# DLRM tower on one core: first layer in five K-blocks with four packing transfers per tile, and the last two MLPs rearranged

## The chip, the core and the metric

The kernel runs on one core of a Trainium2 chip. The metric is the device time of one execution in microseconds (us). Five engines work side by side: TensorE (PE in the profile), VectorE (DVE), ScalarE (ACT), GpSimd (POOL) and SyncE (SP, which here only starts transfers). Each has its own queue of instructions and runs it in order; they wait for one another through semaphores.

## What is computed

2048 samples; each picks one row of 256 values from each of 32 embedding tables. The dot products of all pairs of a sample's 32 rows (496 of them) and 16 dense values are the input of an MLP 512 -> 512 -> 256 -> 1.

```python
e = jnp.stack([tbl_0[ids[:, 0]], ..., tbl_31[ids[:, 31]]], axis=1)   # 2048 x 32 x 256
dots = jnp.einsum('bnd,bmd->bnm', e, e)
z = dots[:, iu, ju]                                                  # i < j, 496 per sample
h = jnp.concatenate([z, dense_ctx], axis=1)                          # 512
h = jnp.maximum(h @ W_top1 + b_top1, 0.0)                            # 512 x 512
h = jnp.maximum(h @ W_top2 + b_top2, 0.0)                            # 512 x 256
y = h @ W_top3                                                       # 256 x 1
```

## The kernel before

**Tiles and gathers.** The samples go through in 16 tiles of 128. GpSimd gathers embedding rows by an indirect transfer, 128 rows at a time (L347), 32 gathers for tile 0 and 27 for each other tile, 437 in all, into a ring of 20 buffers. Of tiles 1 to 15 the rows of the five smallest tables are not gathered but picked out of SBUF by TensorE, with one-hot matrices that VectorE makes (L495): a pick is 48 bf16 matmuls (`pick_rows`, L399), five per tile, and ScalarE copies its result (`copy_picked`, L571).

**The main loop** runs over pairs of gathers, 219 of them, numbered q; i is the number of a pair within its tile (0 to 12 or 13). Every engine walks the same loop in its own queue. For each q TensorE transposes the pair (`transpose_pair`, L361, two or four f32 transposes of 128x128), then multiplies the shares that are due (`multiply`, L382: a share is 64 small matmuls 32x32 in all, eight shares per tile), then does a pick at i = 6, 8, 9, 11 and 12 for the next tile, and then a piece of the MLP of the tile two back: first layer (`layer1`, L414) two output blocks at i = 0 and two at i = 2, second layer (`layer2`, L433) at i = 4, third (`layer3`, L440) at i = 7. Even pairs are copied out of PSUM by VectorE, odd ones by ScalarE (L256).

ScalarE's order within one q is: its copy of the pair if q is odd, its quadrants of the dot products, `copy_picked` for a pick of this i, then `relu1` (at i = 3), then `relu2` (at i = 5, that is `LAYER2_AT + 1`).

**The dot products.** A tile's products come in two units of two steps each. VectorE and ScalarE copy two quadrants each out of PSUM (`dots_of_quadrant`): for tiles 0 to 13, per quadrant four copies of 32 partitions x 64 columns into `dots` (L285) and one copy of 16 partitions x 256 into `low` (L287). Products of fields 16 to 31 with all others lie in `dots`; those among fields 0 to 15 lie in `low`, and SyncE moves them into the unused places of `dots` by 15 transfers per tile and one more for the dense values (L321, L323). The packed input is four K-blocks of 128 (`NJ` = 4), so `layer1` takes 4 matmuls per output block, 16 per tile. An f32 matmul is recorded as two instructions. `layer1` waits for the packing of its tile (semaphore `packed`).

**The last two tiles** are not packed: their products go to `wide` in eight K-blocks (L281), and `plain_layer1` (L425) takes 8 matmuls per output block with its own weights. The first layer of tile 14 runs inside tile 15 at i = 9 to 12. After the loop TensorE does the last shares, then `layer2` and `layer3` of tile 14, then all of tile 15's MLP: four blocks of the first layer, `relu1` on all of them, second layer, `relu2`, third layer. All of it uses the one bank `mlp_ps`, so the first layer of tile 15 waits until `y` of tile 14 is copied out (L513). Shares of tile 15 come two pairs after the last pair they need (`LAST_LAG` = 2).

Of the kernel before, what the change touches and what calls it, by code (L numbers as in the profile page):

```python
# [5 lines left out]
ALU = mybir.AluOpType  # L6
# [6 lines left out]
P = 128  # L13
Q = 32
NF = 32
HALF = NF // 2
NJ = HALF // 4
NJP = NF // 4
STEPS = 4
# [29 lines left out]
LAST_LAG = 2  # L49
# [5 lines left out]
LAYER2_AT = 4  # L55
LAYER3_AT = 7
PLAIN_LAYER1_AT = [9, 10, 11, 12]


def dlrm_tower(  # L60
# [16 lines left out]
    DENSE, B = dense_t.shape  # L77
# [7 lines left out]
    assert DH == 2 and DENSE == HALF and HALF == 16 and KH == 4 and NB2 == 2 and SS == P // FG  # L85
# [24 lines left out]

    def turns():

        together = 0
        return [(2 * m, 2 * m + 1) for m in range(together)] + [(q,) for q in range(2 * together, NQ)]
# [47 lines left out]
    with ExitStack() as ctx:  # L162
# [16 lines left out]
        low = sb("low", [P, HALF, P])  # L179
# [54 lines left out]
        h2_ready = sem("h2_ready")  # L234
        layer3_done = sem("layer3_done")
# [5 lines left out]
        out_row = out.rearrange("b o -> o b")  # L241

# [31 lines left out]
        def dots_of_quadrant(copy, t, u, q):  # L274
            steps = units_of(t)[u]
            src = gram_ps[Q * q:Q * q + Q, unit_number(t, u) % 2, 0:GROUPS * len(steps), :].rearrange("p g j -> p j g")
            here = slice(SS * steps[0] + q, SS * (steps[-1] + 1), 4)
            if plain(t):
                for jj in range(P // Q):
                    lo = 1 if jj == 0 else 0  # L280
                    last = copy(wide[Q * jj:Q * jj + Q, t % 2, lo:NJP, here], src[:, NJP * jj + lo:NJP * jj + NJP, :])  # L281
                return last
            for jj in range(P // Q):
                j0 = HALF + NJ * jj
                copy(dots[Q * jj:Q * jj + Q, t % 2, :, here], src[:, j0:j0 + NJ, :])  # L285
            own = Q * (t % 2)
            return copy(low[own:own + HALF, :, here], src[0:HALF, 0:HALF, :])  # L287

        @block.sync
        def _(sp):  # L290
# [16 lines left out]
            for t in range(NT - 2):  # L307
# [45 lines left out]
        def _(pe):  # L353
# [50 lines left out]
            def layer1(t, b):  # L404
                if b == 0:
                    pe.wait_ge(dots_low, unit_number(t + 1, 0))
                    pe.wait_ge(dots_high, unit_number(t + 1, 0))
                    pe.wait_ge(packed[t % 2], 16 * HALF * (t // 2 + 1))
# [9 lines left out]
            def plain_layer1(t, b):  # L418
                if b == 0:
# [3 lines left out]
                    pe.wait_ge(y_copied, t)  # L423
                for j in range(NJP):
                    last = nc.tensor.matmul(mlp_ps[:, b, :], w1_last_sb[:, j, b * P:(b + 1) * P], wide[:, t % 2, j, :],  # L425
                                            start=(j == 0), stop=(j == NJP - 1))
# [16 lines left out]

            pe.wait_ge(ident_ready, 1)
            for turn in turns():
                for q in turn:
                    transpose_pair(q)
                for q in turn:
                    t, i = place_of(q)
                    for due in shares_due(q):  # L450
                        multiply(*due)
                    for u, f in picks_due(t, i):
                        pick_rows(u, f)
                    if t >= 2:
                        for b in LAYER1_AT.get(i, []):
                            layer1(t - 2, b)
                        if i == LAYER2_AT:
                            layer2(t - 2)
                        if i == LAYER3_AT:
                            layer3(t - 2)  # L460
                    if t == LAST and i in PLAIN_LAYER1_AT:
                        plain_layer1(t - 1, PLAIN_LAYER1_AT.index(i))
            for due in shares_due(NQ):
                multiply(*due)
            layer2(LAST - 1)
            layer3(LAST - 1)
            for b in range(KH):
                plain_layer1(LAST, b)
            layer2(LAST)
            layer3(LAST)  # L470

        @block.vector
        def _(dve):
# [35 lines left out]
            def copy_y(t):  # L509
# [3 lines left out]
                nc.vector.tensor_copy(y[:, t % 2, :], mlp_ps[0:1, 2, :]).then_inc(y_copied, 1)  # L513
# [10 lines left out]
            for turn in turns():  # L524
                for q in turn:
                    if q % 2 == 0:
                        copy_pair(q)
                for q in turn:
                    t, i = place_of(q)
                    for unit in units_done(q - 1):  # L530
                        copy_dots(*unit, 0)
                    for unit in units_done(q - 2):
                        copy_dots(*unit, 1)
                    if t == 0 and i in SPLIT_AT:
                        split_table(2 * SPLIT_AT.index(i))
                        split_table(2 * SPLIT_AT.index(i) + 1)
                    while hots < len(pick_order) and pick_order[hots][0] <= q + HOT_LEAD:
                        make_hot(hots)
                        hots += 1
                    if t >= 2 and i == LAYER3_AT + 1:  # L540
                        copy_y(t - 2)
# [5 lines left out]
            copy_y(LAST - 1)  # L547
# [3 lines left out]
        def _(act):  # L551
# [40 lines left out]

            act.dma_start(base[:, 0:STARTS[1]], table_base[:, 0:STARTS[1]]).then_inc(base_loaded, 16)
            act.dma_start(base[:, STARTS[1]:], table_base[:, STARTS[1]:]).then_inc(ids_loaded, 16)
            for turn in turns():
                for q in turn:
                    if q % 2 == 1:
                        copy_pair(q)
                for q in turn:
                    t, i = place_of(q)  # L600
                    for unit in units_done(q - 1):
                        copy_dots(*unit, 2)
                    for unit in units_done(q - 2):
                        copy_dots(*unit, 3)
                    if t == 0 and i in SPLIT_AT:
                        keep_parts(2 * SPLIT_AT.index(i))
                        keep_parts(2 * SPLIT_AT.index(i) + 1)
                    for u, f in picks_due(t, i):
                        copy_picked(u, f)
                    if t >= 2 and i == max(LAYER1_AT) + 1:  # L610
                        relu1(t - 2)
                    if t >= 2 and i == LAYER2_AT + 1:
                        relu2(t - 2)
                    if t == LAST and i == PLAIN_LAYER1_AT[-1]:
                        relu1(t - 1)
# [5 lines left out]
            relu2(LAST - 1)  # L621
            relu1(LAST)
            relu2(LAST)
# [69 lines left out]
```

## Time and profile before

| | us |
|---|---|
| median of 3 runs | 596.73 (594.83 to 599.28) |
| the profiled execution, its own time | 592.69 |
| its span, first to last instruction | 590.9 |
| TensorE busy | 540.7 (92%) |
| GpSimd busy | 418.0 (71%) |
| VectorE busy | 315.9 (53%) |
| ScalarE busy | 276.7 (47%) |

Durations come from the one profiled execution. Outside its span lie 1.8 us of its own time. Busy time of TensorE is that of pipelined instructions whose ends are modelled: a stretched group of matmuls shows as busy.

### The profile page before, as it was taken

To read this page: it belongs to the slowest core of one execution; us is meant where nothing else is said; L and a number is where in the kernel's file an instruction comes from. 1 tells how busy PE (TensorE), PEld (TensorE's weight loads), DVE (VectorE), ACT (ScalarE), POOL (GpSimd) and SP (SyncE) were. 2 spreads that over 40 slices of the span, in tenths; PEclk is the share of its full clock that TensorE was granted. 3 is DMA by queue.
4 is the path that set the end of the run, shared out by engine and by line. 5 is a ranking of instruction groups with operands and counts; after the bars stand their busy time and mean duration, and the time that the engine had idled before them with its cause. 6 is when DMAs were issued, how large, how long until landed. Compare 5 with 4: busy or idle time off the path is not lost.

```text
span 590.9 us, 30275 instructions
## 1 busy us (share of the span) xinstructions
PE 540.7 (92%) x13562; PEld 497.6 (84%) x13562; DVE 315.9 (53%) x1088; ACT 276.7 (47%) x641; POOL 418.0 (71%) x444
## 2 busy tenths in 40 slices
PE   1777799999998999999999999999999999989787
PEld 1665689998997889988888989999989889979676
DVE  2997535745553644746364464646554464453540
ACT  2675436263553535455244454537255453624471
POOL 6777777777777777777777777777777777777300
PEclk9997799999999999999999999999999999999999
DMA  6785343443434344343433444343433434336200
GB/s 183 242 297 164 109 119 108 115 122 112 119 109 123 110 113 119 108 123 112 120 108 110 122 113 121 108 123 110 124 111 110 119 110 124 110 110 227 86 2 2
DMA packets 30838, 72.07 MB, mean 122 GB/s; under 512 B 10563, under 2 KB 15189, under 8 KB 30453
## 3 DMA queue, kind: packets, MB, share of 16 engines
q0 software_dynamic: 20976, 57.31, 34.0%
q1 hardware_dynamic: 9444, 12.61, 7.3%
q8 instruction: 107, 1.75, 1.2%
q10 hardware_dynamic: 288, 0.22, 0.1%
q14 instruction: 23, 0.18, 0.1%
HBM read 69.23 MB, written 0.01 MB: 117 GB/s over the span
## 4 chain that ended last, share of the span: by engine, by line
PE 83%; POOL 8%; issue 5%; ACT 3%; DMA 1%; DVE 0%; ACTq 0%
PE pick_ps L399 34%; PE gram_ps L382 17%; PE tr_ps L361 15%; PE mlp_ps L414 9%; POOL emb L347 8%; PE mlp_ps L433 5%; PE mlp_ps L425 3%; ACT h L584 1%; PE mlp_ps L440 1%; ACT xt L256 1%; ACT wide L281 1%; DMA emb<-tables,rows 0%; DMA base<-table_base 0%; ACT h L590 0%; DVE y L513 0%
## 5 line engine op out<-in xcount | busy, mean ns | idle before, releaser
L347 POOL DMA_INDIRECT emb<-tables,rows x437 | 417.2, 955 | 134.5 <-issue 130.1
L399 PE MATMUL pick_ps<-hot,parts 128*128 128x128 bf16 x3600 | 219.3, 220 | 5.5 <-DVE hot L495 3.7
L399 PEld LDWEIGHTS pick_ps<-hot,parts 128*128 128x128 bf16 x3600 | 204.3, 98 | 11.9 <-issue 7.8
L256 DVE COPY xt<-tr_ps 128x512 f32<-128x512 f32 (+1 forms) x129 | 82.5, 656 | 150.9 <-PE tr_ps L361 150.3
L495 DVE TENSOR_SCALAR hot<-want,row_of 128x128 bf16<-128x128 uint16 x600 | 106.4, 275 | 90.5 <-PE pick_ps L399 73.8
L361 PE MATMUL tr_ps<-ident,emb 128*128 128x128 f32 x874 | 129.7, 281 | 23.8 <-DMA emb<-tables,rows 13.7
L571 ACT COPY xt<-pick_ps 128x256 f32<-128x256 f32 x75 | 46.3, 617 | 190.6 <-PE pick_ps L399 169.7
L382 PEld LDWEIGHTS gram_ps<-xt 128*32 128x32 f32 x8192 | 99.0, 111 | 42.4 <-issue 37.0
L382 PE MATMUL gram_ps<-xt 128*32 128x32 f32 x8192 | 121.8, 201 | 12.2 <-issue 9.5
L361 PEld LDWEIGHTS tr_ps<-ident,emb 128*128 128x128 f32 x874 | 98.2, 144 | 27.5 <-issue 24.1
L256 ACT COPY xt<-tr_ps 128x512 f32<-128x512 f32 (+1 forms) x129 | 82.7, 665 | 69.6 <-PE tr_ps L361 67.9
L285 DVE COPY dots<-gram_ps 32x64 f32<-32x64 f32 x224 | 59.3, 265 | 6.9 <-PE gram_ps L382 2.2
L285 ACT COPY dots<-gram_ps 32x64 f32<-32x64 f32 x224 | 60.2, 269 | 4.0 <-PE gram_ps L382 0.8
L414 PE MATMUL mlp_ps<-dots,w_sb 128*128 128x128 f32 x448 | 55.8, 278 | 0.0
L414 PEld LDWEIGHTS mlp_ps<-dots,w_sb 128*128 128x128 f32 x448 | 52.2, 192 | 0.6
L433 PE MATMUL mlp_ps<-h,w_sb 128*128 128x128 f32 x256 | 32.4, 280 | 4.0 <-ACT h L584 4.0
L287 DVE COPY low<-gram_ps 16x256 f32<-16x256 f32 x56 | 34.5, 616 | 0.7
L287 ACT COPY low<-gram_ps 16x256 f32<-16x256 f32 x56 | 34.5, 616 | 0.7
L433 PEld LDWEIGHTS mlp_ps<-h,w_sb 128*128 128x128 f32 x256 | 29.8, 192 | 5.4 <-ACT h L584 5.2
L584 ACT ACTIVATE h<-mlp_ps,b_sb 128x128 f32<-128x128 f32 x64 | 18.3, 371 | 23.2 <-PE mlp_ps L414 12.1
L577 ACT COPY parts<-rest 128x1024 bf16<-128x1024 bf16 x10 | 10.5, 1045 | 12.8 <-DVE rest L505 12.8
L425 PE MATMUL mlp_ps<-wide,parts 128*128 128x128 f32 x128 | 15.4, 277 | 0.5 <-DVE y L513 0.5
(21 smaller groups left out, 112.0 us busy)
## 6 DMA issues: line engine op xcount, KB each, us to landing
emb<-tables,rows POOLq DMA_INDIRECT x437
stage<-picked SPq DMA_DIRECT2D x10, 512.0 KB, 4.1
want<-picked_ids SPq DMA_DIRECT2D x15, 160.0 KB
parts<-w_last SPq DMA_DIRECT2D x1, 2048.0 KB
w_sb<-w SPq DMA_DIRECT2D x1, 1024.0 KB
w_sb<-w SPq DMA_DIRECT2D x1, 512.0 KB
out<-y SPq DMA_DIRECT2D x16, 0.5 KB
dots<-low SPq DMA_DIRECT2D x14, 7.5 KB
```

The costliest lines, as they stand in the source:

```text
L256: return copy(here.rearrange("p h s (a f) -> p a h s f", f=nf), src)
L285: copy(dots[Q * jj:Q * jj + Q, t % 2, :, here], src[:, j0:j0 + NJ, :])
L287: return copy(low[own:own + HALF, :, here], src[0:HALF, 0:HALF, :])
L347: nc.gpsimd.indirect_dma_start(out=emb[:, g % RING, :], out_offset=None, in_=tables, in_offset=bass.IndirectOffsetOnAxis(ap=rows[:, g:g + ...
L361: last = nc.tensor.transpose(tr_ps[:, q % TR_SLOTS, a, h, :], emb[:, g % RING, h * P:(h + 1) * P], ident[:, :])
L382: last = nc.tensor.matmul(gram_ps[Q * c:Q * c + Q, n % 2, GROUPS * (s - steps[0]) + g, :], x, x, start=(h == 0), stop=(h == DH - 1))
L399: last = nc.tensor.matmul(pick_ps[:, h, :], parts[:, i, f, v, h * P:(h + 1) * P], hot[:, n % 2, v, :], start=(v == 0 and i == 0), stop=(v ...
L414: last = nc.tensor.matmul(mlp_ps[:, b, :], w1_sb[:, j, b * P:(b + 1) * P], dots[:, t % 2, j, :], start=(j == 0), stop=(j == NJ - 1))
L425: last = nc.tensor.matmul(mlp_ps[:, b, :], w1_last_sb[:, j, b * P:(b + 1) * P], wide[:, t % 2, j, :], start=(j == 0), stop=(j == NJP - 1))
L433: last = nc.tensor.matmul(mlp_ps[:, b, :], w2_sb[:, k, b * P:(b + 1) * P], h1[:, k, :], start=(k == 0), stop=(k == KH - 1))
L495: last = nc.vector.tensor_scalar(hot[:, n % 2, v, :], want[:, t % 2, f, :], row_of[:, v:v + 1], None, ALU.is_equal)
L571: nc.scalar.copy(xt[:, :, t % 2 * P:(t % 2 + 1) * P, NF - K + f], pick_ps[:, 0:DH, :]).then_inc(pick_copied, 1)
```

## The change

**Five K-blocks.** The split between `dots` and `low` moves from field 16 to field 12 (`NA` = 12). `dots` has five columns per quadrant (`NJ` = 5), so the copies of L285 become 32 x 80 and that of L287 becomes 12 x 192. `low` is packed by three transfers (`PACKS`) and the dense values by one, each of several columns at once: four in place of 16. `layer1` takes 5 matmuls per output block in place of 4.

**Order in the loop.** `layer2` moves from i = 4 to i = 5, and with it `relu2` from i = 5 to i = 6. For tile 14, `plain_layer1` moves to i = 8 to 11 of tile 15, `relu1` to i = 12, `layer2` to i = 12 and `layer3` to i = 13, with `relu2` there too. `LAST_LAG` becomes 1.

**The end.** Tile 15's MLP uses banks of its own: the four blocks of the first layer go into the transposes' banks, the two halves of the second into `mlp_ps` and `pick_ps`, the third into `gram_ps`. ScalarE signals each block of the first layer as it is done, and the second layer takes its K-blocks one by one between the blocks of the first. The two halves of `relu2` are split over ScalarE and VectorE.

```diff
-HALF = NF // 2
-NJ = HALF // 4
+NA = 12
+NJ = (NF - NA) // 4
+PACKS = [(jj, NJ * jj, min(NJ, NA - NJ * jj)) for jj in range(-(-NA // NJ))]
-LAST_LAG = 2
+LAST_LAG = 1
-LAYER2_AT = 4
+LAYER2_AT = 5
-PLAIN_LAYER1_AT = [9, 10, 11, 12]
+PLAIN_LAYER1_AT = [8, 9, 10, 11]
+PLAIN_LAYER2_AT = 12
+PLAIN_LAYER3_AT = 13
...
-                for c in range(HALF - 1):
-                    jj, j = divmod(c + 1, NJ)
-                    sp.dma_start(dots[Q * jj + HALF + c + 1:Q * jj + Q, t % 2, j, :],
-                                 low[own + c + 1:own + HALF, c, :]).then_inc(packed[t % 2], 16)
-                sp.dma_start(dots[HALF:Q, t % 2, 0, :], dense_t[:, t * P:(t + 1) * P]).then_inc(packed[t % 2], 16)
+                for jj, c, n in PACKS:
+                    sp.dma_start(dots[Q * jj + SHIFT + c:Q * jj + SHIFT + NA, t % 2, 0:n, :],
+                                 low[own + c:own + NA, c:c + n, :]).then_inc(packed[t % 2], 16)
+                sp.dma_start(dots[DENSE_AT:Q, t % 2, 0:DENSE_COLS, :],
+                             dense_by_row[:, :, t * P:(t + 1) * P]).then_inc(packed[t % 2], 16)
...
+            def last_layer2_step(k):
+                pe.wait_ge(last_h1_ready, k + 1)
+                low_half = nc.tensor.matmul(last_layer2(0), w2_sb[:, k, 0:P], h1[:, k, :],
+                                            start=(k == 0), stop=(k == KH - 1))
+                high_half = nc.tensor.matmul(last_layer2(1), w2_sb[:, k, P:H2], h1[:, k, :],
+                                             start=(k == 0), stop=(k == KH - 1))
...
-            layer2(LAST - 1)
-            layer3(LAST - 1)
-            for b in range(KH):
-                plain_layer1(LAST, b)
-            layer2(LAST)
-            layer3(LAST)
+            plain_layer1(LAST, 0)
+            for k in range(KH):
+                if k + 1 < KH:
+                    plain_layer1(LAST, k + 1)
+                last_layer2_step(k)
+            last_layer3()
...
+            def last_relu1():
+                for b in range(KH):
+                    act.wait_ge(layer1_done, LAST * KH + b + 1)
+                    nc.scalar.activation(h1[:, b, :], last_layer1(b), ACT.Relu, bias=b1_sb[:, b:b + 1]).then_inc(last_h1_ready, 1)
```

## Rows read from the trace of the kernel before

**Rows 1.** The page: span, busy time by engine, the chain that ended last.
```profile
span 590.9 us, 30275 instructions
PE 540.7 (92%) x13562; PEld 497.6 (84%) x13562; DVE 315.9 (53%) x1088; ACT 276.7 (47%) x641; POOL 418.0 (71%) x444
PE 83%; POOL 8%; issue 5%; ACT 3%; DMA 1%; DVE 0%; ACTq 0%
```

**Rows 2.** Who waited for whom: us in total, times, longest; whole span.
```profile
POOL emb L347 <- PE tr_ps L361: 2.7, 9, 0.3
```

**Rows 3.** The same of TensorE alone, from 0 to 60 us, then 100 to 545.
```profile
PE tr_ps L361 <- DMA emb<-tables,rows: 13.7, 3, 10.8
...
PE mlp_ps L433 <- ACT h L584: 2.7, 6, 0.7
```

**Rows 4.** Instructions in order of time, GpSimd: the last gather.
```profile
552.34 0.95 POOL L347 DMA_INDIRECT emb<-tables,rows  x1 [0.30 <-issue]
```

**Rows 5.** Groups by line and shape: busy us, mean ns | idle before, releaser.
```profile
L382 PE MATMUL gram_ps<-xt 128*32 128x32 f32 x8192 | 121.8, 201 | 12.2 <-issue 9.5 <-DVE xt L256 0.5
L285 DVE COPY dots<-gram_ps 32x64 f32<-32x64 f32 x224 | 59.3, 265 | 6.9 <-PE gram_ps L382 2.2 <-remote 1.7
L287 DVE COPY low<-gram_ps 16x256 f32<-16x256 f32 x56 | 34.5, 616 | 0.7
```

**Rows 6.** Instructions in order of time, one tile: start, us, engine, line.
```profile
400.06 0.76 PE L382 MATMUL gram_ps<-xt 128*32 128x32 f32 x64
...
411.82 2.85 PE L399 MATMUL pick_ps<-hot,parts 128*128 128x128 bf16 x48
...
412.62 0.62 ACT L590 ACTIVATE h<-mlp_ps,b_sb 128x128 f32<-128x128 f32 x2
...
414.71 0.60 ACT L571 COPY xt<-pick_ps 128x256 f32<-128x256 f32 x1 [0.86 <-PE pick_ps L399]
...
414.96 0.61 PE L440 MATMUL mlp_ps<-h,w_sb 128*128 128x128 f32 x4
```

**Rows 7.** SyncE in order of time, one tile's fifteen packing transfers.
```profile
105.95 11.66 SPq L321 DMA_DIRECT2D dots<-low  x15
```

**Rows 8.** Busy time in the 14 packing bursts: `gram_ps` instructions, then all PE.
```profile
67.00:79.80 12.80, 3.16 (x180) 0.89 0.41 113
...
519.60:531.50 11.90, 3.08 (x176) 1.00 0.38 108
sum 178.50, PE 42.37; mean PE 3.03
...
sum 178.50, PE 169.42; mean PE 12.10
```

**Rows 9.** The same two in the 14 stretches after the bursts.
```profile
79.80:105.90 26.10, 5.08 (x410) 1.00 0.40 115
...
531.50:545.00 13.50, 3.29 (x210) 1.00 0.63 212
sum 299.50, PE 64.48; mean PE 4.61
...
sum 299.50, PE 296.07; mean PE 21.15
```

**Rows 10.** DMA queues of the page: packets, MB, share of 16 engines.
```profile
q8 instruction: 107, 1.75, 1.2%
```

**Rows 11.** Instructions in order of time, tile 15 and the end.
```profile
549.29 0.25 PE L382 MATMUL gram_ps<-xt 128*32 128x32 f32 x3 [1.50 <-issue]
...
567.44 2.05 PE L425 MATMUL mlp_ps<-wide,parts 128*128 128x128 f32 x16
...
570.09 4.40 DVE L281 COPY wide<-gram_ps 32x56 f32<-32x56 f32 x16
...
576.93 7.38 PE L425 MATMUL mlp_ps<-wide,parts 128*128 128x128 f32 x64 [0.46 <-DVE y L513]
...
589.06 0.28 DVE L513 COPY y<-mlp_ps 1x128 f32<-1x128 f32 x1 [12.28 <-PE mlp_ps L440]
```

More of the change, by code:

```diff
@@ L76, in dlrm_tower @@
     D = tables.shape[1]
-    DENSE, B = dense_t.shape
+    B = dense_t.shape[1]
     H1 = w1.shape[2]
@@ L178, in dlrm_tower @@
         dots = sb("dots", [P, 2, NJ, P])
-        low = sb("low", [P, HALF, P])
+        low = sb("low", [P, NA, P])
         wide = sb("wide", [P, 2, NJP, P])
@@ L283, in dots_of_quadrant @@
             for jj in range(P // Q):
-                j0 = HALF + NJ * jj
+                j0 = NA + NJ * jj
                 copy(dots[Q * jj:Q * jj + Q, t % 2, :, here], src[:, j0:j0 + NJ, :])
             own = Q * (t % 2)
-            return copy(low[own:own + HALF, :, here], src[0:HALF, 0:HALF, :])
+            return copy(low[own:own + NA, :, here], src[0:NA, 0:NA, :])
         @block.sync
@@ L442, in layer3 @@
                 last.then_inc(layer3_done, 1)
-            pe.wait_ge(ident_ready, 1)
[L445 to L462, printed above, removed]
+            def last_layer2_step(k):
[4 more added lines that the diff above has]
+                                             start=(k == 0), stop=(k == KH - 1))
+                if k == KH - 1:
+                    low_half.then_inc(last_layer2_low_done, 1)
+                    high_half.then_inc(last_layer2_high_done, 1)
@@ new lines, in last_layer3 @@
+            def last_layer3():
+                pe.wait_ge(last_h2_low_ready, 1)
+                nc.tensor.matmul(last_layer3_ps, w3_sb[:, 0:1].to_broadcast([P, P]), h2[:, 0, :], start=True, stop=False)
+                pe.wait_ge(last_h2_high_ready, 1)
+                nc.tensor.matmul(last_layer3_ps, w3_sb[:, 1:2].to_broadcast([P, P]), h2[:, 1, :],
+                                 start=False, stop=True).then_inc(layer3_done, 1)
+            pe.wait_ge(ident_ready, 1)
+            for q in range(NQ):
+                transpose_pair(q)
+                t, i = place_of(q)
+                for due in shares_due(q):
+                    multiply(*due)
+                for u, f in picks_due(t, i):
+                    pick_rows(u, f)
+                if t >= 2:
+                    for b in LAYER1_AT.get(i, []):
+                        layer1(t - 2, b)
+                    if i == LAYER2_AT:
+                        layer2(t - 2)
+                    if i == LAYER3_AT:
+                        layer3(t - 2)
+                if t == LAST and i in PLAIN_LAYER1_AT:
+                    plain_layer1(t - 1, PLAIN_LAYER1_AT.index(i))
+                if t == LAST and i == PLAIN_LAYER2_AT:
+                    layer2(t - 1)
+                if t == LAST and i == PLAIN_LAYER3_AT:
+                    layer3(t - 1)
@@ L620, in _ @@
                 copy_dots(*unit, 3)
-            relu2(LAST - 1)
-            relu1(LAST)
-            relu2(LAST)
+            last_relu1()
+            last_relu2_low()
 def kernel(**inputs):
```

125 lines of the change are left out of this document (74 added, 51 removed).

## The prediction

> **What bounds the kernel now.** I read the page first: TensorE is busy for 92% of the span and the chain that ended last runs over it for 83% [rows 1]. GpSimd is the engine to weigh against it. Each gather takes 0.95 us and 0.30 us of issue, so 1.25 us, and the 437 of them make 546 us [rows 4]: it is at work nearly as long as TensorE. Two views decide which of the two leads. In the list of waits GpSimd hardly waits for TensorE, 2.7 us in all [rows 2]; TensorE waits for gathers only in the first 60 us, and between 100 and 545 us the longest item that has a name is 2.7 us for `relu1` [rows 3]. And the last gather starts at 552.3 us, while TensorE begins the block of matmuls ahead of its last pair at 567.4 [rows 4, 11]: it ends some 16 us behind, having waited for gathers at the start. So TensorE falls slowly behind, by about 1 us a tile, and is the bound in the loop. Whatever is added to its queue after 66 us is paid in full; if the lag reaches what 20 buffers allow, GpSimd waits, and that costs nothing.
>
> **The fifth K-block.** It adds 4 matmuls a tile, for 14 tiles, 56 in all, and each is recorded as two instructions, so 112. At the end of the kernel 64 such instructions run alone in 7.38 us, 0.115 us each [rows 11]. 112 x 0.115 = +12.9 us, all on the path. The copies out of PSUM move 4 x 80 + 192 = 512 columns per quadrant, as before (4 x 64 + 256). A copy of 64 columns took 265 ns and one of 256 took 616 [rows 5], so one of 80 lies between these, nearer the first: +0.03 us four times, and about -0.1 us for `low`. I take nothing, and what is left over falls on VectorE and ScalarE, which are idle half of the time [rows 1].
>
> **Moving `layer2` from i = 4 to 5.** It gives `relu1` one more pair's transposes of time. The wait of TensorE there, 2.7 us over six tiles [rows 3], goes: -2.7 us.
>
> **Moving `relu2` from i = 5 to 6.** This is where the change speaks against itself. There is a pick at i = 6, and in ScalarE's queue `copy_picked` stands ahead of `relu2` in the same step. `copy_picked` can't start before TensorE has done the pick; `relu2` is therefore now behind the pick, and `layer3` comes at i = 7, only one pair's transposes later. Before, `relu2` had run at 412.62, during the pick. The rows give the new order: the pick's copy runs from 414.71 to 415.31, `relu2` takes 0.62 to 415.93, and TensorE sees it 0.05 later, at 415.98. `layer3` had run at 414.96 [rows 6]. So it is late by 1.0 us. Behind it in TensorE's queue stands the next pair and everything else; nothing covers it. It happens in tiles 2 to 14, where there are picks: 13 x 1.02 = +13.3 us. Its ends are 0, should the engine make good the wait elsewhere (a rival below), and 15 with a wait of 1.15.
>
> **The packing.** SyncE issues the 15 transfers of a tile in 11.7 us [rows 7], and dense values after it, long before `layer1` needs them, so no wait goes away. But TensorE is slower while they run. In the 14 bursts (178.5 us) the share matmuls took 42.37 us for 2443 instructions, 17.3 ns each, and TensorE stood idle for 178.5 - 169.42 = 9.1 us [rows 8]. In the 14 stretches between them it was 64.48 us for 4860, 13.3 ns each, and 3.4 us idle, of which 2.7 are the wait named above [rows 9, 3]. At the outer rates the bursts would cost 2443 x 4.0 ns = 9.9 us less in stretched matmuls and 8.7 us less in idle time: 18.6 us. Nothing in the list of waits is named for it. If the transfers cause it, it should go with their number and with the time they are being issued, 4 in place of 16: three quarters, -14.0 us. The ends: 0, if it is not they that cause it or if bytes count (120 rows of 512 bytes before, 144 after), and -18.6, if all of it goes. I take -14.0: the slow spots sit inside the bursts and hardly elsewhere.
>
> The Trainium skill, "DMA: Bandwidth & Descriptors", section "Issuing engines are not separate DMA queues", says that transfers of all engines interleave on the same 16 DMA engines; that bears on how packing could reach TensorE at all. Its page "Runtime: NRT & Kernel Launch", section "Instruction fetch mechanics", says that instructions come in blocks of 16 KiB through a DMA queue of the sequencer's own and that crossing a block is mostly hidden; the trace agrees with the size, 1.75 MB in 107 packets [rows 10]. By that rule the bursts would have nothing to slow down, the -14.0 would be 0, and the sum would be the one of the first rival below.
>
> **The end.** Before, the fourth block of tile 14's first layer starts at 567.4 and the last `y` is done at 589.3 [rows 11]. After, two things come forward. Tile 14's `layer2` at i = 12 has to wait for ScalarE, which in that step copies the pair (0.7), four pieces of the products (1.1, a quarter of the 4.40 for 16) and does `relu1` (1.14, four blocks): about 3 us of idle TensorE. `layer3` at i = 13 waits some 0.6 us for `relu2`. In return only 8 copies, not 16, are left after the last shares (2.2 us in place of 4.4), and tile 15's first layer needn't wait for tile 14's `y`. From 569.2 I get: `layer2` at 572.3, `layer3` at 575.1, last shares until 577.3, copies until 579.6. Tile 15's MLP took 589.34 - 576.93 = 12.4 us; with its second layer between the blocks and one `relu` of 0.3 us exposed in place of four, 7.4 + 1.4 + 0.5 + 0.5 + 0.4 + 0.5 = 10.7 us or slightly less. End at 590.1: +0.8 us, with bounds of -3 (no wait at i = 12) and +2.
>
> **Sum.** 592.7 + 12.9 - 2.7 + 13.3 - 14.0 + 0.8 = 603.0 us on the basis of the profiled execution. The median of the runs before lies 4.0 us above that execution, so I forecast 607.0 us.
>
> **Rivals.**
> *The slow spots are not the packing's.* They may belong to the loop's densest stretch of short instructions, the shares and picks from i = 8 on, which always falls inside the burst. Then nothing is won, and the time is 607.0 + 14.0 = 621.0. For it: in tile 15, with no packing, TensorE has a gap too, of 1.50 us before a share's last matmuls [rows 11]. Against: the stretches after the bursts hold shares and picks as well, and are not slow [rows 9]. A variant of it gives my time by another way: the new wait of 1.0 us ahead of that stretch lets the supply of instructions catch up, and most of its 13.3 us is returned there: about 608.
> *All of the bursts' slowness goes.* Then 607.0 - 4.6 = 602.4, just within 1% of before.
> *Faster.* The one way I see is that packing slows TensorE beyond its bursts too. The shares took 121.8 us for 8192 instructions and stood after 12.2 us of idle time [rows 5], while the shortest share took 0.76 us for 64, 11.9 ns each [rows 6], which would be 97.3 us. If all the difference, 24.5 + 12.2 = 36.7 us, were due to it, the time would be 621.0 - 36.7 = 584.3, 2% below before. It decides from 30 us of relief on. Against: between the bursts, with no packing transfer about, the shares still run at 13.3 ns.
> *The fifth block is hidden* because GpSimd leads: it would take 12.9 off. The lag of 16 us at the end speaks against it, so I give it no chance of its own.
>
> **How the numbers follow.** My forecast has 0.40, its variant at 608 0.15, the rival without relief 0.20, full relief 0.15, faster 0.10. The range leaves out the last one and what lies beyond the ends: 598 to 622 us. A measurement of this kernel can tell about 1% from no change, 590.8 to 602.7. Forecast, variant and no relief are slower by more than that, less a little for errors of the terms: 0.70. Within 1%: 0.20. Faster: 0.10.
>
> **What would show it.** In the profile after: 560 instructions of `layer1` at the same 0.115 us; a new wait of TensorE's `layer3` for `relu2` of about 1.0 us, 13 times; no wait of `layer2` for `relu1` in the loop; idle time of TensorE and the time of a share in the shorter bursts and in the same stretch of the tile; waits of GpSimd for transposes in the later tiles; at the end, an idle TensorE of 3 us at i = 12. I am wrong if `layer3` doesn't wait, or if TensorE's idle time and stretched shares fall by much more or less than 14 us.

## The result

| | before | after |
|---|---|---|
| median of 6 runs, us | 597.48 (594.73 to 601.49) | 602.76 (600.99 to 607.25) |
| profiled execution, its own time | 592.69 | 607.25 |
| its span | 590.9 | 605.5 |

The ratio is 1.0087, with a 95% interval of 1.0044 to 1.013: 5.3 us slower, just under the 1% taken as the bound of what can be told from no change. I had forecast 607.0 us, 10.3 above the median then known, inside a range of 598 to 622; what came lies in it, on the same side, at half the distance. The profiled execution of the changed kernel is the slowest of its six, so its pair with the one of before shows 14.6 us, of which 9 are not typical. Medians here are over all executions of a kernel; ratios leave out the few that ran over 1.5% above the fastest of the same kernel.

The page of the changed kernel, to be held against [rows 1], and its groups of `gram_ps`, the first layer and the third layer, against [rows 5]; its columns are those named there:

```profile
span 605.5 us, 30332 instructions
PE 552.3 (91%) x13674; PEld 511.2 (84%) x13674; DVE 315.5 (52%) x1089; ACT 275.1 (45%) x640; POOL 419.9 (69%) x444
...
L400 PE MATMUL gram_ps<-xt 128*32 128x32 f32 x8192 | 113.8, 200 | 5.9 <-issue 5.3
...
L432 PE MATMUL mlp_ps<-dots,w_sb 128*128 128x128 f32 x560 | 68.3, 277 | 0.1
...
L462 PE MATMUL mlp_ps<-h,w_sb 128*128 128x128 f32 x60 | 10.7, 300 | 9.7 <-ACT h L636 9.7
```

The first layer's group of before:

```profile
L414 PE MATMUL mlp_ps<-dots,w_sb 128*128 128x128 f32 x448 | 55.8, 278 | 0.0
```

Three terms of the prediction can be read there. The first layer has 560 instructions in 68.3 us, 12.5 us more than before and 0.12 us each. The share matmuls take 113.8 us and stand after 5.9 us of idle time; they had 121.8 and 12.2 [rows 5]: 14.3 us less, close to the 14.0 of the forecast. And the third layer now stands after 9.7 us of waiting for `relu2`.

The wait itself, in the list of waits of TensorE between 100 and 550 us, against [rows 3], and GpSimd's wait for the transposes, in the list of the whole span, against [rows 2]:

```profile
PE mlp_ps L462 <- ACT h L636: 8.5, 13, 0.7
PE gram_ps L400 <- issue: 1.5, 4, 0.6
...
POOL emb L365 <- PE tr_ps L379: 9.3, 20, 2.3
```

Thirteen times, as forecast, and the wait of `layer2` for `relu1` is gone. GpSimd waits 9.3 us for TensorE where it had waited 2.7, as forecast for a TensorE that falls further behind. In order of time, one tile, against [rows 6]:

```profile
419.05 2.84 PE L417 MATMUL pick_ps<-hot,parts 128*128 128x128 bf16 x48
421.73 0.61 PE L379 MATMUL tr_ps<-ident,emb 128*128 128x128 f32 x4
422.99 0.71 PE L462 MATMUL mlp_ps<-h,w_sb 128*128 128x128 f32 x4 [0.66 <-ACT h L636]
...
421.93 0.59 ACT L617 COPY xt<-pick_ps 128x256 f32<-128x256 f32 x1 [1.15 <-PE pick_ps L417]
422.32 0.62 ACT L636 ACTIVATE h<-mlp_ps,b_sb 128x128 f32<-128x128 f32 x2
```

From the pick's start to the third layer it is 3.94 us, where it had been 414.96 - 411.82 = 3.14 [rows 6]. So it is 0.8 us late, not 1.0; `relu2` starts 0.2 us before the copy ahead of it has ended.

**Stages.** I call the loop what lies between the first block of tile 0's first layer and that of tile 13's, thirteen tiles. In order of time, before:

```profile
89.91 1.95 PE L414 MATMUL mlp_ps<-dots,w_sb 128*128 128x128 f32 x16
...
540.66 2.05 PE L414 MATMUL mlp_ps<-dots,w_sb 128*128 128x128 f32 x16
```

and after:

```profile
90.73 2.40 PE L432 MATMUL mlp_ps<-dots,w_sb 128*128 128x128 f32 x20
...
546.80 2.47 PE L432 MATMUL mlp_ps<-dots,w_sb 128*128 128x128 f32 x20
```

That is 450.8 against 456.1 us in the loop, +5.3. From there to the span's end it is 50.2 against 58.7 us, +8.5, where I had expected +1.7 (the end's 0.8 and the first layer's 0.9 of that tile). Tile 15 and the end, in order of time, against [rows 11]:

```profile
575.46 2.05 PE L447 MATMUL mlp_ps<-wide,parts 128*128 128x128 f32 x16
...
579.78 1.14 ACT L630 ACTIVATE h<-mlp_ps,b_sb 128x128 f32<-128x128 f32 x4
...
580.98 3.45 PE L455 MATMUL mlp_ps<-h,w_sb 128*128 128x128 f32 x16 [3.03 <-ACT h L630]
...
588.96 0.32 PE L400 MATMUL gram_ps<-xt 128*32 128x32 f32 x11 [1.98 <-issue]
...
591.55 5.44 PE L447 MATMUL tr_ps<-wide,parts 128*128 128x128 f32 x32 [2.28 <-DVE wide L299]
...
603.61 0.28 DVE L555 COPY y<-gram_ps 1x128 f32<-1x128 f32 x1 [0.59 <-PE gram_ps L480]
```

and the same end by stretches (length and busy time of each engine, then granted clock, DMA share, GB/s):

```profile
579.00:581.00 2.00, 0.02 (x1) 0.02 (x1) 0.00 (x0) 1.94 (x8) 0.00 (x0) 1.00 0.00 0
581.00:583.00 2.00, 2.00 (x11) 2.00 (x12) 0.00 (x0) 0.99 (x4) 0.00 (x0) 0.59 0.00 0
583.00:585.00 2.00, 1.85 (x9) 1.45 (x8) 0.11 (x1) 0.54 (x2) 0.00 (x0) 0.55 0.00 0
...
592.00:594.00 2.00, 2.00 (x12) 2.00 (x11) 0.00 (x0) 0.00 (x0) 0.00 (x0) 0.50 0.03 8
```

The idle 3 us at i = 12 is there (3.03), as forecast. What I had not seen is what follows it: the granted clock falls to 0.59 and 0.55, where 0.50 is half of full speed, that is 1.2 GHz for 2.4. Sixteen instructions of the second layer take 3.45 us for 2.05. The clock is back at 1.00 from 585 to 589.5 us and falls a second time, to 0.50, after two more idle stretches of TensorE, 1.98 us ahead of the last of the shares and 2.28 us for the last copies: the first 32 instructions of the last first layer take 5.44 us where [rows 11] have 64 in 7.38. The second fall is not a lasting part of the change: the fourth and the tenth run below have the same 2.3 us ahead of that layer, and their clock stays at 1.00 there.

### The profile page after: what moved, and what is told of

The parts are those of the page before. It is cut to its first block, busy times and chain, and to the rows that moved or that the text cites. A ratio compares the mean times of both kernels' runs of the same rounds, so it can differ in the third digit from the quotient of the medians.

```text
span 605.5 us, 30332 instructions
## 1 busy us (share of the span) xinstructions
PE 552.3 (91%) x13674; PEld 511.2 (84%) x13674; DVE 315.5 (52%) x1089; ACT 275.1 (45%) x640; POOL 419.9 (69%) x444
## 2 busy tenths in 40 slices
DMA packets 27477, 72.18 MB, mean 119 GB/s; under 512 B 8574, under 2 KB 11562, under 8 KB 27092
## 3 DMA queue, kind: packets, MB, share of 16 engines
q8 instruction: 108, 1.77, 1.2%
## 4 chain that ended last, share of the span: by engine, by line
PE 83%; POOL 8%; issue 4%; ACT 3%; DMA 1%; DVE 0%; DVEq 0%; POOLq 0%
PE pick_ps L417 33%; PE gram_ps L400 16%; PE tr_ps L379 14%; PE mlp_ps L432 11%; POOL emb L365 8%; PE mlp_ps L455 5%; PE mlp_ps L462 2%; PE tr_ps L447 1%; PE mlp_ps L447 1%; ACT xt L617 1%; ACT h L636 1%; DMA emb<-tables,rows 0%; ACT h L630 0%; ACT xt L274 0%; DVE wide L299 0%
## 5 line engine op out<-in xcount | busy, mean ns | idle before, releaser
L400 PEld LDWEIGHTS gram_ps<-xt 128*32 128x32 f32 x8192 | 93.6, 110 | 33.2 <-issue 26.8
L400 PE MATMUL gram_ps<-xt 128*32 128x32 f32 x8192 | 113.8, 200 | 5.9 <-issue 5.3
L303 ACT COPY dots<-gram_ps 32x80 f32<-32x80 f32 x224 | 66.9, 299 | 4.5 <-PE gram_ps L400 1.3
L432 PE MATMUL mlp_ps<-dots,w_sb 128*128 128x128 f32 x560 | 68.3, 277 | 0.1
L303 DVE COPY dots<-gram_ps 32x80 f32<-32x80 f32 x224 | 65.7, 293 | 3.5 <-PE gram_ps L400 0.4
L432 PEld LDWEIGHTS mlp_ps<-dots,w_sb 128*128 128x128 f32 x560 | 64.7, 192 | 0.8 <-issue 0.2
L455 PE MATMUL mlp_ps<-h,w_sb 128*128 128x128 f32 x240 | 31.7, 287 | 4.5 <-ACT h L630 3.0
L455 PEld LDWEIGHTS mlp_ps<-h,w_sb 128*128 128x128 f32 x240 | 29.3, 199 | 5.8 <-ACT h L630 3.7
L305 DVE COPY low<-gram_ps 12x192 f32<-12x192 f32 x56 | 27.8, 497 | 0.8
L305 ACT COPY low<-gram_ps 12x192 f32<-12x192 f32 x56 | 27.9, 498 | 0.7
L462 PE MATMUL mlp_ps<-h,w_sb 128*128 128x128 f32 x60 | 10.7, 300 | 9.7 <-ACT h L636 9.7
L462 PEld LDWEIGHTS mlp_ps<-h,w_sb 128*128 128x128 f32 x60 | 7.8, 188 | 13.4 <-ACT h L636 13.4
```

The costliest lines, as they stand in the source:

```text
L305: return copy(low[own:own + NA, :, here], src[0:NA, 0:NA, :])
L400: last = nc.tensor.matmul(gram_ps[Q * c:Q * c + Q, n % 2, GROUPS * (s - steps[0]) + g, :], x, x, start=(h == 0), stop=(h == DH - 1))
L432: last = nc.tensor.matmul(mlp_ps[:, b, :], w1_sb[:, j, b * P:(b + 1) * P], dots[:, t % 2, j, :], start=(j == 0), stop=(j == NJ - 1))
L455: last = nc.tensor.matmul(mlp_ps[:, b, :], w2_sb[:, k, b * P:(b + 1) * P], h1[:, k, :], start=(k == 0), stop=(k == KH - 1))
L462: last = nc.tensor.matmul(mlp_ps[:, 2, :], w3_sb[:, b:b + 1].to_broadcast([P, P]), h2[:, b, :], start=(b == 0), stop=(b == NB2 - 1))
```

## The experiments

All ratios are against the kernel before, timed again beside each group of runs on the same chip. Each run has one profiled execution, and it lies up to 0.8% from the median of its kernel, so differences of 2 or 3 us between two profiles are not told apart from noise. The state of my theory before the first four: the three parts of the change add, the packing bursts slow TensorE by their transfers, the new wait isn't given back.

**1. Only the second layer's move.** An edit of the kernel before:

```diff
-LAYER2_AT = 4
+LAYER2_AT = 5
```

> The kernel before with one edit: the second layer at i = 5 instead of 4 (and relu2 at 6). My theory, parts that add: TensorE's wait of layer3 for relu2 appears 13 times at 0.8 us as in the changed kernel, 10.5 us, and the 2.7 us wait of layer2 goes, so +8 us (ratio about 1.013). The rival, that the new wait only lets TensorE's supply of instructions catch up ahead of the dense stretch: the share matmuls get faster by what the wait costs, and the time stays within 2 us of before.

Measured 608.23 us, ratio 1.0207 (1.0148 to 1.0267). TensorE waits 13 times for `relu2`:

```profile
PE mlp_ps L440 <- ACT h L590: 8.6, 13, 0.7
PE gram_ps L382 <- issue: 4.6, 13, 0.9
...
92.50 1.95 PE L414 MATMUL mlp_ps<-dots,w_sb 128*128 128x128 f32 x16
...
554.48 2.02 PE L414 MATMUL mlp_ps<-dots,w_sb 128*128 128x128 f32 x16
```

The loop takes 462.0 us, 11.2 more. The share matmuls, 121.3 us, are as slow as before (121.8), so nothing is given back: the variant of my first rival, in which the wait helps the supply of instructions, is out. The loss is 12 us and not the 8 that the rows give; in this execution the picks also took 223.4 us for 219.3, and what the other 4 us are is not shown.

**2. Only the five blocks and the four transfers.** The kernel before with

```diff
-HALF = NF // 2
-NJ = HALF // 4
+NA = 12
+NJ = (NF - NA) // 4
+PACKS = [(jj, NJ * jj, min(NJ, NA - NJ * jj)) for jj in range(-(-NA // NJ))]
```

and what hangs on it (copies, `PACKS` transfers, weights), nothing else.

> The kernel before with the five K-blocks and the four packing transfers only. My theory: +12.9 us for 112 more instructions of the first layer, -14 us because TensorE is no longer slowed in the packing bursts, so -1 us, between -6 and +2. The rival that the slow spots belong to the loop's schedule and not to the transfers: +12 to +13 us, and share matmuls at 14.9 ns each as before.

Measured 584.84 us, ratio 0.9821 (0.9778 to 0.9864): 10.7 us faster. That is far more than the -1 expected, and beyond the -6 of its range.

```profile
L388 PE MATMUL gram_ps<-xt 128*32 128x32 f32 x8192 | 115.9, 201 | 2.8 <-issue 1.4 <-DVE xt L262 0.5
...
88.52 2.40 PE L420 MATMUL mlp_ps<-dots,w_sb 128*128 128x128 f32 x20
...
534.89 2.47 PE L420 MATMUL mlp_ps<-dots,w_sb 128*128 128x128 f32 x20
```

**3. The same work, sixteen transfers.** As the second, with one transfer per column:

```diff
-                for jj, c, n in PACKS:
-                    sp.dma_start(dots[Q * jj + SHIFT + c:Q * jj + SHIFT + NA, t % 2, 0:n, :],
-                                 low[own + c:own + NA, c:c + n, :]).then_inc(packed[t % 2], 16)
+                for c in range(NA):
+                    jj, j = divmod(c, NJ)
+                    sp.dma_start(dots[Q * jj + SHIFT + NJ * jj:Q * jj + SHIFT + NA, t % 2, j, :],
+                                 low[own + NJ * jj:own + NA, c, :]).then_inc(packed[t % 2], 16)
```

and four of them for the dense values.

> As the run with five K-blocks and four transfers, but the same rectangles are moved by sixteen transfers: one for each of the twelve columns and one for each of the four dense columns. Bytes and TensorE's work are equal to that run. If the number of transfers slows TensorE, this is 12 to 14 us slower than it, +12 us against before, with share matmuls at 14.5 to 15 ns each and some 6 us more of idle time. If bytes or the loop's schedule do it, the two are equal.

Measured 607.37 us, ratio 1.0182 (1.0117 to 1.0246).

```profile
L390 PE MATMUL gram_ps<-xt 128*32 128x32 f32 x8192 | 122.5, 200 | 12.3 <-issue 8.6 <-DVE xt L262 0.5
...
89.27 2.40 PE L422 MATMUL mlp_ps<-dots,w_sb 128*128 128x128 f32 x20
...
553.92 2.47 PE L422 MATMUL mlp_ps<-dots,w_sb 128*128 128x128 f32 x20
```

The loop is 464.7 us against 446.4, 18.3 more with the same bytes and the same work of every engine, where I expected 12 to 14; by the ratios it is 0.036 x 596 = 21.5 us. The share matmuls and their idle time are back at the 121.8 and 12.2 of before. So the slow spots are the packing's: the rival that gives them to the loop's schedule falls. SyncE takes 8.88 + 1.44 us to issue a tile's sixteen transfers here, and 2.28 + 0.70 us for the four of the second run. And the loop is 13.9 us longer than before's 450.8, where the fifth block of 13 tiles should give 11.9: with sixteen transfers it is paid in full.

**4. Only tiles 14 and 15.** The kernel before with

```diff
-LAST_LAG = 2
+LAST_LAG = 1
-PLAIN_LAYER1_AT = [9, 10, 11, 12]
+PLAIN_LAYER1_AT = [8, 9, 10, 11]
+PLAIN_LAYER2_AT = 12
+PLAIN_LAYER3_AT = 13
```

and the new end (`last_layer2_step`, `last_relu1`, own banks).

> The kernel before with only the changes to tiles 14 and 15: LAST_LAG 1, tile 14's MLP inside tile 15, tile 15's MLP in banks of its own. My prediction's working gave +0.8 us. The profile of the changed kernel says more: from the start of the fourth block of tile 14's first layer to the last y 28.4 us against 21.9 before, so +6 us, of which 3 to 4 us because the granted clock fell after the idle stretch at i = 12. If that lower clock comes with the new order, it is seen again here and the time is +5 to +7 us; if it was an accident of one execution, +2 to +3 us.

Measured 598.84 us, ratio 1.0041 (1.0 to 1.0083), +2.4 us. The lower clock comes with the new order here too, after an idle stretch of 3.04 us at the same place:

```profile
574.38 3.53 PE L449 MATMUL mlp_ps<-h,w_sb 128*128 128x128 f32 x16 [3.04 <-ACT h L624]
...
571.00:575.00 4.00, 0.96 (x7) 0.72 (x5) 0.00 (x0) 3.50 (x12) 0.00 (x0) 0.89 0.01 4
575.00:577.00 2.00, 2.00 (x11) 2.00 (x11) 0.00 (x0) 0.41 (x2) 0.00 (x0) 0.50 0.00 0
```

For the case that the lower clock is seen again I had expected +5 to +7 us; it was seen in this profile, and the time came out at +2.4 (0 to 5).

Together the parts are checked against the whole: alone they give 1.0207, 0.9821 and 1.0041, together +0.69%, and the whole change +0.87% (0.44 to 1.3). They add within what can be measured.

**5. `relu2` ahead of the pick's copy.** An edit of the changed kernel, in ScalarE's loop:

```diff
+                if t >= 2 and i == LAYER2_AT + 1:
+                    relu2(t - 2)
                 for u, f in picks_due(t, i):
                     copy_picked(u, f)
                 if t >= 2 and i == max(LAYER1_AT) + 1:
                     relu1(t - 2)
-                if t >= 2 and i == LAYER2_AT + 1:
-                    relu2(t - 2)
```

> The changed kernel with one edit: in ScalarE's queue relu2 of step i = 6 stands ahead of copy_picked. My theory: TensorE's 13 waits of layer3 for relu2 go, and the wait of layer2 for relu1 stays away, so 12 to 15 us less than the changed kernel: ratio to before 0.982 to 0.99. The rival, that moving layer2 costs time for another reason than its place behind the pick's copy: within 3 us of the changed kernel.

Measured 596.15 us, ratio 0.9976 (0.9937 to 1.0014), about 6.6 us less than the changed kernel, half of what I expected: I had asked for more than the 13 waits, 8.5 us in the list, can give. The loop does what the theory says:

```profile
89.24 2.40 PE L432 MATMUL mlp_ps<-dots,w_sb 128*128 128x128 f32 x20
...
535.02 2.47 PE L432 MATMUL mlp_ps<-dots,w_sb 128*128 128x128 f32 x20
```

445.8 us, 10.3 less than 456.1, and there is no wait for `relu2` left between 100 and 545 us. Both profiles are of the slowest execution of their kernel (601.1 us here, for a median of 596.2); two that lie near their medians say the same, the tenth run below with the changed kernel's loop (454.0 us, from 89.03 to 543.02) and the sixth with this one's (444.1 us, from 88.52 to 532.57), 9.9 us apart. So the cost is the place behind the pick's copy. In tile 15 of this profile the clock was low several times; since it is the slowest of twelve, that isn't typical, and what the kernel usually loses at its end is not shown by it.

**6. The same, with the end rearranged.** Tile 14's second layer after the last shares, its third behind the first block of tile 15's first layer:

```diff
             for due in shares_due(NQ):
                 multiply(*due)
+            layer2(LAST - 1)
             plain_layer1(LAST, 0)
+            layer3(LAST - 1)
```

> As the run with relu2 first, and tile 14's second layer after the loop's last shares, its third layer behind the first block of tile 15's first layer; tile 15's MLP stays in banks of its own. My theory: the idle 3 us at i = 12 and the lower clock after it go, the second layer of tile 14 covers the last copies, and tile 15's first layer starts right after these: 5 to 8 us less than the run with relu2 first, ratio to before 0.97 to 0.98. The rival, that the end is set by the last copies and the MLP alone: 0 to 2 us less.

Measured 587.16 us, ratio 0.9854 (0.9805 to 0.9904), 1.2% less than the fifth, as much as expected, though above the ratio of 0.97 to 0.98 that I had named; in its profile the granted clock stays at 1.00 until the last 3 us. So the order with the idle stretch at i = 12 was costly; how much of that was idle time and how much the clock is not taken apart here. But it isn't below the second run, which has the old order in tile 15.

**7 and 8. What it is in the transfers.** The seventh leaves one sample out of each packing transfer within SBUF, so that columns no longer join into long pieces:

```diff
-                    sp.dma_start(dots[Q * jj + SHIFT + c:Q * jj + SHIFT + NA, t % 2, 0:n, :],
-                                 low[own + c:own + NA, c:c + n, :]).then_inc(packed[t % 2], 16)
+                    sp.dma_start(dots[Q * jj + SHIFT + c:Q * jj + SHIFT + NA, t % 2, 0:n, 0:P - 1],
+                                 low[own + c:own + NA, c:c + n, 0:P - 1]).then_inc(packed[t % 2], 16)
```

> Five K-blocks and four packing transfers as in the second run, but each packing transfer leaves out the last of the 128 samples, so that its columns are no longer one contiguous piece per partition: 99 pieces of 508 bytes in place of 31 long ones, as many pieces as the sixteen transfers move (the output of one sample per tile is then not the reference's). If the number of transfers slows TensorE, the time is that of the second run, ratio 0.98. If the number of pieces does, it is that of the sixteen transfers, ratio 1.018.

The long pieces are 21 per tile, one per row of each rectangle (12 + 7 + 2), and not 31: the two pages list 28569 packets against 27477 in the second run, 1092 or 14 x 78 more, and 99 - 21 = 78.

The eighth moves one row with each of sixteen transfers, an edit of the third run (and the dense values likewise, one row each):

```diff
-                    sp.dma_start(dots[Q * jj + SHIFT + NJ * jj:Q * jj + SHIFT + NA, t % 2, j, :],
-                                 low[own + NJ * jj:own + NA, c, :]).then_inc(packed[t % 2], 16)
+                    sp.dma_start(dots[Q * jj + SHIFT + NA - 1:Q * jj + SHIFT + NA, t % 2, j, :],
+                                 low[own + NA - 1:own + NA, c, :]).then_inc(packed[t % 2], 16)
```

> Five K-blocks and sixteen packing transfers, but each moves a single row of 512 bytes (most of the packing is left out, so the output is not the reference's). If the number of transfers slows TensorE, the time is that of the sixteen full transfers, ratio 1.015 to 1.02. If bytes or pieces do, it is near the second run, ratio 0.98 to 0.985.

Measured 585.04 us, ratio 0.9811 (0.9747 to 0.9875), and 591.35 us, ratio 0.9941 (0.9908 to 0.9974). Many pieces in four transfers cost nothing that can be measured. Sixteen transfers of a row cost some 7 us over four, where sixteen full ones cost 22, so neither of the two times that I had named for the eighth came: the number counts, but it is not all. Nor is it the time for which SyncE is issuing, which is the same for full transfers (the third run, first line) and for single rows (the eighth):

```profile
106.46 8.88 SPq L327 DMA_DIRECT2D dots<-low  x12
...
106.02 9.35 SPq L327 DMA_DIRECT2D dots<-low  x12
```

**9. Five blocks and the end alone.** The second run with only the end of the sixth; against the sixth:

```diff
-LAYER2_AT = 5
+LAYER2_AT = 4
-LAST_LAG = 1
+LAST_LAG = 2
-PLAIN_LAYER1_AT = [8, 9, 10, 11]
+PLAIN_LAYER1_AT = [9, 10, 11, 12]
...
-                if t == LAST and i == PLAIN_LAYER1_AT[-1] + 1:
+                if t == LAST and i == PLAIN_LAYER1_AT[-1]:
                     relu1(t - 1)
```

> Five K-blocks and four packing transfers, the loop order, PLAIN_LAYER1_AT and LAST_LAG of the kernel before, and only the very end changed: tile 15's MLP in banks of its own, tile 14's second layer after the last shares and its third behind the first block of tile 15's first layer. My theory: the end's gain is worth 3 to 4 us when nothing waits inside tile 15, so about 581.5 us, ratio 0.975 to 0.978 against 0.982 for the five blocks alone. The rival, that the end is no shorter whatever the banks: 0.982.

Measured 582.59 us (581.91 to 582.89), ratio 0.9751 (0.971 to 0.9792): the fastest of all, 2.5% below before and 3.3% below the changed kernel. The rearranged end (tile 14's last layers moved, banks of their own for tile 15) is worth 2 to 4 us over the second run once nothing waits ahead of it; which of its pieces gives them is not shown. This is the version to keep.

**10. The idle stretch filled.** The changed kernel with thirteen matmuls of no use ahead of tile 14's second layer:

```diff
                 if t == LAST and i == PLAIN_LAYER2_AT:
+                    pe.wait_ge(pick_copied, len(pick_order))
+                    for n in range(13):
+                        nc.tensor.matmul(pick_ps[:, 0, :], w2_sb[:, 0, 0:P], ident[:, :], start=True, stop=True)
                     layer2(t - 1)
```

> The changed kernel with thirteen matmuls of no use (26 instructions, 2.9 us at full clock) ahead of tile 14's second layer at i = 12, where TensorE stood idle for 3 us. If the idle stretch is what lets the granted clock fall to 0.5, it stays at 1.00 there, the second layer takes 2.0 us and not 3.5, and the time is 1 to 5 us less than the changed kernel's 602.8, ratio about 1.000 to 1.006. If the clock falls for another reason, the time is that of the changed kernel, 1.009.

Measured 599.93 us, ratio 1.0038 (1.0003 to 1.0073): half a per cent, 3 us, less than the changed kernel with more work, but the two intervals overlap, so the gain is not shown. By stretches and in order of time:

```profile
578.00:581.00 3.00, 2.84 (x25) 2.65 (x25) 0.00 (x0) 2.79 (x11) 0.00 (x0) 1.00 0.00 0
581.00:584.00 3.00, 2.50 (x102) 2.14 (x103) 1.76 (x6) 0.62 (x2) 0.00 (x0) 1.00 0.01 3
...
564.17 0.46 PE L400 MATMUL gram_ps<-xt 128*32 128x32 f32 x31 [1.98 <-issue]
564.55 3.07 PE L447 MATMUL mlp_ps<-wide,parts 128*128 128x128 f32 x16
...
576.61 3.07 PE L503 MATMUL pick_ps<-ident,w_sb 128*128 128x128 f32 x26
579.83 2.05 PE L455 MATMUL mlp_ps<-h,w_sb 128*128 128x128 f32 x16 [0.16 <-ACT h L633]
```

At i = 12 the clock stays at 1.00 and the second layer takes 2.05 us for 3.45. So in this place the clock fell in all three profiles with the idle stretch and not in the one with it filled. Elsewhere this profile has a fall of its own: after an idle stretch of 1.98 us a block of the first layer takes 3.07 us for 2.05.

**11. Sixteen transfers, all rows, 16 bytes of each.** Against the third run (and the dense values likewise):

```diff
-                    sp.dma_start(dots[Q * jj + SHIFT + NJ * jj:Q * jj + SHIFT + NA, t % 2, j, :],
-                                 low[own + NJ * jj:own + NA, c, :]).then_inc(packed[t % 2], 16)
+                    sp.dma_start(dots[Q * jj + SHIFT + NJ * jj:Q * jj + SHIFT + NA, t % 2, j, 0:4],
+                                 low[own + NJ * jj:own + NA, c, 0:4]).then_inc(packed[t % 2], 16)
```

> Five K-blocks and the sixteen packing transfers with all their rows, but of each row only 4 of the 128 samples, 16 bytes for 512 (the rest of the packing is left out, so the output is not the reference's). Before: 16 full transfers 607.4 us, 16 of one row 591.4, 4 with as many pieces 585.0. If what slows TensorE is how many rows a short transfer is spread over and not the bytes, this is near the sixteen full ones, 604 to 608, ratio 1.012 to 1.02. If it is bytes, it is near 591, ratio 0.994.

Measured 605.74 us, ratio 1.0136 (1.0072 to 1.0201): as slow as the full ones within the intervals, with a thirty-second of the bytes. The loop, from 89.80 to 553.82 us by the same two rows, takes 464.0 us against 464.7. No effect of the bytes can be seen.

**12. No packing at all**, the four K-blocks of before:

```diff
-                for c in range(HALF - 1):
-                    jj, j = divmod(c + 1, NJ)
-                    sp.dma_start(dots[Q * jj + HALF + c + 1:Q * jj + Q, t % 2, j, :],
-                                 low[own + c + 1:own + HALF, c, :]).then_inc(packed[t % 2], 16)
-                sp.dma_start(dots[HALF:Q, t % 2, 0, :], dense_t[:, t * P:(t + 1) * P]).then_inc(packed[t % 2], 16)
...
-                    pe.wait_ge(packed[t % 2], 16 * HALF * (t // 2 + 1))
```

> The kernel before with its four K-blocks and no packing transfers and no dense ones (that part of the first layer's input is left out, so the output is not the reference's). If TensorE stays the bound once the bursts are gone, the first layer's four blocks give 12.9 us less than the five-block kernel: about 572 us, ratio 0.96. If GpSimd's 1.25 us per gather then sets the pace, 27 x 1.25 = 33.8 us a tile, 13 tiles 439 us against 446 in the five-block kernel: about 578 to 580 us, ratio 0.97.

Measured 583.38 us, ratio 0.9768 (0.9712 to 0.9824). The rows that decide:

```profile
L377 PE MATMUL gram_ps<-xt 128*32 128x32 f32 x8192 | 110.9, 201 | 0.8 <-DVE xt L256 0.5
...
PE tr_ps L356 <- issue: 9.1, 14, 1.9
...
88.54 1.95 PE L408 MATMUL mlp_ps<-dots,w_sb 128*128 128x128 f32 x16
...
528.16 2.05 PE L408 MATMUL mlp_ps<-dots,w_sb 128*128 128x128 f32 x16
```

The loop takes 439.6 us, 33.8 a tile, which is 27 x 1.25 us: GpSimd's pace. TensorE now stands idle ahead of its transposes, 14 times; the profile names no releaser, and that it is the gathers is read from the pace. With 12.9 us less of work than the second run it is only 0.5% faster, within the two intervals.

## Why the prediction was right in sign and twice too far

**The bound.** TensorE leads in the loop before: right; but the remark that GpSimd has a slack of about 1 us a tile should have been used. I gave the fifth block hidden behind GpSimd no chance. With the bursts gone much of it is hidden: four blocks without packing 0.9768, five blocks with four transfers 0.9821, a difference of 3 us and not 12.9 (in the loops of the profiles 6.8 us).

**The fifth block.** 12.5 us in the group of the first layer for the 12.9 forecast, and the loop of the third run pays it all. The copies out of PSUM cost nothing: right.

**The packing.** The mechanism was right, and this is the step that failed, as a size. "4 in place of 16: three quarters, -14.0 us" rests on two things: an excess of 18.6 us in the bursts, and that it goes with the number of transfers. With TensorE's work equal (third run against second) the relief is 18.3 us in the loop of the profiles and 21.5 by the ratios. Over the whole kernel the share matmuls and the idle time ahead of them give 16.1 of it (134.8 against 118.7 us). Another 2.6 are the picks (220.1 against 217.5), a term that the working put at nothing without a reason. In the kernel before the picks are slower in the bursts too; the same two views as [rows 8, 9], for the picks alone:

```profile
sum 178.50, PE 104.37; mean PE 7.45
...
sum 299.50, PE 99.14; mean PE 7.08
```

In the bursts that is 1711 instructions at 61.0 ns, outside 1685 at 58.8: 3.7 us more excess, 22.3 in all. Whether a quarter of it is left with four transfers is open. Without any packing the share matmuls and their idle time come to 111.7 us, 7 less than with four transfers, but that run goes at GpSimd's pace, which by itself gives TensorE time. One count in the working was wrong as well: after the change 99 rows of `low` are packed per tile (30.0, 17.5 and 2.0 KB), not 144, so the bytes fall and do not rise.

Put in the sum as -21.5 in place of -14.0, the forecast would have been 599.5, 2.8 us above before, for 10.3 forecast and 5.3 measured. The net of the second part is then -8.6, and -10.7 was measured.

**`relu2` behind the pick.** Right in mechanism and place: 13 waits, fully paid (first run, +12; fifth run, -10.3 in the loop). The size was right in part by luck. I had 13 waits of 1.02 us, 13.3 in all; the list has 8.5 us for the thirteen, and one tile is 0.8 us late. With the 2.7 us of the old wait that makes +6 to +8 for the move, where I had +10.6 and the first run gave +12.3; 4 to 6 us of it have no row.

**The end.** +0.8 was forecast, with bounds of -3 and +2; alone it is +2.4 (0 to 5). The 3 us of idle time were in the working, the clock that they bring down was not.

By parts: +10.6, -1.1 and +0.8 forecast; +12.3, -10.7 and +2.4 measured, where the whole is +5.2 (2.6 to 7.7). The packing and its fifth block gave 9.6 us more than forecast, the two losses cost 3.3 us more. That the time of the rival in which all of the bursts' slowness goes, 602.4, is nearly the measured 602.8 is luck in the same way: its relief of 18.6 lies between the 18.3 and the 21.5 measured, but its net for the packing and the fifth block, -5.7, is 5 us short of the -10.7 measured, and its two losses are 3.3 us too small. The rival that wanted 30 us of relief is out, since even without packing the shares' group is only 22.3 us shorter.

**The rules that I weighed.** The Trainium skill, "Runtime: NRT & Kernel Launch", "Instruction fetch mechanics", has instruction blocks fetched mostly hidden; I worked out that by it no relief would come. The third run speaks against that outcome: 18.3 us came from transfers alone. Whether it is the fetching of instructions that they disturb is not shown; the profile files much of TensorE's idle time ahead of the shares under "issue", that is, with no releaser named (8.6 of 12.3 us in the third run, 1.4 of 2.8 in the second).

## What to carry to other kernels

An engine that is bound can be slowed by work that no wait connects to it: compare its time per instruction and its idle time inside and outside the windows of each group of small transfers, for every kind of instruction that runs there, and let a run that changes only the number of transfers give the size. When an operation moves to another step, read the order of *every* queue in that step; here one line's place in ScalarE's queue cost some 10 us in the loop. And before a stall is placed near the end, add what the clock does after it.

## What the runs showed of the hardware

**Small packing transfers slow TensorE, by their number and the rows each spans, with no effect of the bytes to be seen.** Most of them move `low` within SBUF, the last of each tile bring the dense values. The loop in the profiles: four transfers per tile 446.4 us; four with 99 short pieces 444.0 (from 88.69 to 532.67 by the same two rows as above); sixteen of one row 451.7 (from 89.09 to 540.77); sixteen with all rows and 16 bytes each 464.0; sixteen full ones 464.7. It is not the number of pieces either: the pages list

```profile
DMA packets 32098, 71.49 MB, mean 121 GB/s; under 512 B 13656, under 2 KB 16448, under 8 KB 31712
```

for sixteen transfers of one row, and

```profile
DMA packets 29830, 72.20 MB, mean 120 GB/s; under 512 B 9834, under 2 KB 14180, under 8 KB 29444
```

for sixteen full ones, so the single rows are cut into more packets than the two to twelve rows are, and yet disturb less. That the rows count was tried with sixteen transfers only. What the mechanism is stays open.

**The clock after idle stretches of TensorE.** Three profiles with the new tile 15 show the granted clock at 0.5 to 0.6 after an idle stretch of about 3 us at i = 12; with the same stretch filled it stayed at 1.00. Shorter stretches were followed by a fall too, not in every execution. In the tenth run TensorE stood idle for 1.77, 0.85 and 1.98 us between 554 and 564 us, with little work between, and from 566 to 572 us the clock was 0.77; the changed kernel, with 1.38, 0.85 and 1.43 us at the same places, stayed at 1.00. Nor is it bound to the new order: in the second run it was 0.73 and 0.70 in the two stretches of 3 us from 568 on, where the old order stands still for `relu2` and `y`, and in the kernel before, with waits of the same kind, it stayed at 1.00.
